# A fused attention and mixture-of-experts kernel: all four spans of the shared expert ahead of the routed blocks, and a last stage that only mixes

**Trace summary.** The page is one execution under the profiler, slowest core; times in us unless marked ns, Lnnn a source line. Parts: engine busy times, 40 slices in busy tenths (PEclk is TensorE's granted clock), DMA queues, the critical chain, the costliest instruction groups (busy, mean ns, idle before and its releaser), DMA issues.

```text
span 1578.2 us, 19243 instructions; the slowest of 8 cores (1547.0 to 1578.2 us)
## 1 busy us (share of the span) xinstructions
PE 1199.2 (76%) x6410; PEld 554.9 (35%) x6410; DVE 664.0 (42%) x1382; ACT 524.2 (33%) x562; POOL 247.6 (16%) x274
## 2 busy tenths in 40 slices
PE   0577888697642037867879999999999999678855
PEld 0232333232111013423435555555555555333322
DVE  4147587777855305553112222222222222115667
ACT  1147879778832023310111111111111121113122
POOL 4000000000000000000223333333333332112220
PEclk9799899898965567989989999999999999888988
DMA  9999999999999999799871272726713911968763
GB/s 243 146 108 109 105 113 109 121 118 120 118 119 121 123 176 243 266 167 169 183 254 43 65 269 65 248 92 230 265 55 132 403 56 38 302 246 291 254 227 133
DMA packets 59214, 262.05 MB, mean 166 GB/s; under 512 B 24782, under 2 KB 25166, under 8 KB 50640
## 3 DMA queue, kind: packets, MB, share of 16 engines
q0 software_dynamic: 38288, 176.72, 60.4%
q1 hardware_dynamic: 18528, 79.92, 13.7%
q10 hardware_dynamic: 2304, 4.20, 0.7%
HBM read 541.45 MB, written 114.82 MB: 416 GB/s over the span
## 4 chain that ended last, share of the span: by engine, by line
PE 57%; DVE 11%; DMA 9%; ACT 8%; issue 6%; another core or an unknown queue 5%; DVEq 4%; ACTq 0%; POOL 0%; SPq 0%; POOLq 0%
PE po L724 11%; PE pg L694 11%; PE pu L700 11%; DMA wbuf<-wb,idxw 4%; ACT arg L803 4%; PE psc L501 4%; PE po L663 4%; PE pq L474 3%; PE pg L645 3%; PE pq L485 2%; DMA wrtb<-wrt 2%; PE pu L652 2%; DVE arg L982 2%; PE pB L532 1%
## 5 line engine op out<-in xcount | busy, mean ns | idle before, releaser
L803 ACT ACTIVATE arg<-arg 128x2048 bf16<-128x2048 bf16 x128 | 237.6, 1900 | 47.7 <-DVE arg L982 47.3
L854 ACT ACTIVATE sg<-pg 128x384 bf16<-128x384 f32 (+1 forms) x161 | 91.8, 571 | 420.1 <-PE pg L694 259.6
L694 PE MATMUL pg<-wbuf,xT 128*128 128x512 bf16 (+1 forms) x936 | 207.3, 365 | 26.2 <-DMA wbuf<-wb,idxw 25.0
L387 POOL DMA_INDIRECT wbuf<-wb,idxw x148 | 146.4, 989 | 424.2 <-PE pu L700 226.9
L1369 DVE TENSOR_TENSOR hb<-sg,pu 128x512 bf16<-128x512 bf16 (+1 forms) x117 | 75.2, 643 | 316.8 <-PE pu L700 316.8
L501 PE MATMUL psc<-arg,vspb 128*16 128x512 bf16 x512 | 148.2, 420 | 77.3 <-ACT arg L803 76.9
L700 PE MATMUL pu<-wbuf,xT 128*128 128x512 bf16 (+1 forms) x936 | 204.5, 361 | 0.0
L724 PE MATMUL po<-wbuf,hT 128*128 128x512 bf16 x858 | 193.5, 382 | 7.8 <-DMA wbuf<-wb,idxw 7.8
L982 DVE TENSOR_TENSOR arg<-pjw,qw 128x2048 bf16<-128x2048 bf16 x128 | 154.6, 1223 | 48.0 <-PE psc L501 44.5
L861 ACT ACTIVATE yo<-po 128x512 f32<-128x512 f32 x94 | 55.9, 597 | 257.0 <-PE po L724 215.1
L645 PE MATMUL pg<-xmfm,wbuf 128*128 128x512 bf16 x352 | 89.1, 399 | 58.9 <-DMA wbuf<-wp 58.0
(11 more groups left out here) (177 smaller groups left out, 1079.4 us busy)
## 6 DMA issues: line engine op xcount, KB each, us to landing
wb<-wp POOLq DMA_DIRECT2D x12, 2048.0 KB, 284.0
eo_d<-yo SPq DMA_DIRECT2D x39, 512.0 KB
wb<-wp POOLq DMA_DIRECT2D x6, 2816.0 KB, 336.3
wbuf<-wp POOLq DMA_DIRECT2D x6, 2048.0 KB, 57.3
wb<-wp POOLq DMA_DIRECT2D x6, 1536.0 KB, 309.1
wbuf<-wp POOLq DMA_DIRECT2D x3, 2816.0 KB, 92.7
x<-x SPq DMA_DIRECT2D x4, 2048.0 KB, 23.1
x_d<-x SPq DMA_DIRECT2D x16, 512.0 KB, 131.6
```

Of the source, the lines that this page charges most:

```text
L387: e.indirect_dma_start(out=wbuf[b][:, PBASE[q]:PBASE[q] + PIECE[q]], out_offset=None, in_=d_wb[q][0:n * 128, :], in_offset=bass.IndirectOf ...
L694: r = e.matmul(pg[n % 2][:, 0:w], xT[j % 2][:, k * 128:(k + 1) * 128], wbuf[buf_of(j)][:, o:o + w], start=(k == 0), stop=(k == HC - 1))
L803: e.activation(arg[n % NARG][:], arg[n % NARG][:], AF.Tanh).then_inc(S["s_tanh"], 1)
```

**Starting point.**

- time, median of 3 runs: 1569.98 us (1569.46 to 1571.66)
- the profiled execution: 1579.92 us
- span of its slowest core (core 1): 1578.2 us
- spans of the eight cores: 1547.0 to 1578.2 us
- PE busy: 1199.2 us (76%)
- DVE busy: 664.0 us (42%)
- ACT busy: 524.2 us (33%)
- POOL busy: 247.6 us (16%)

**Task.**

```python
# attention part (one row): K = 16 neighbours, additive score
proj, q = pad(ln(x)) @ w2, ln(x) @ w1
weight  = softmax(tanh(proj[t + k] + q[t]) @ v)          # over the 16 k
x = x + ln(sum_k weight[t, k] * pad(ln(x))[t + k])
# feed-forward part: 8 routed experts, 2 for each token, and a shared one; I = 1408
xf = ln(x)
scores = softmax(xf @ w_router.T)
topk_w, topk_idx = top_k(scores, 2);  topk_w /= topk_w.sum() + 1e-20
y  = sum over the token's two experts of topk_w * ((silu(xf @ wg[e]) * (xf @ wu[e])) @ wd[e])
y += (silu(xf @ wg_s) * (xf @ wu_s)) @ wd_s              # the shared expert, every token
x  = x + ln(y)
```

**Modification.**

- Spans 2 and 3 of the shared expert move ahead of the steps, so that all four run in a row from one copy of the weights; the store of these weights and their second load go. All 16 tiles of `ysh` go through memory.
- Routing is done once for all 16 tiles instead of once for each span: 60 slots, one after each matmul group of the four spans, say what each engine does there. The normalization of the first four tiles moves into the end of the attention part.
- The two direct casts into the weight buffers keep their places behind the casts in memory; the one into the shared expert's buffer waits for span 3 instead of span 1. The sixth cast row has one semaphore for each piece.
- The last stage has no matmuls: it mixes the gathered rows with `ysh`, normalizes, adds `x2` and stores. Up to 15 tiles of `x2` and 8 of `ysh` are loaded ahead, in part while the last steps run. The square root is taken for groups of two tiles.

```diff
-N0 = 2 * IC
-N1 = N0 + 3 * NJ
-M0 = 8
+N0 = NSP * IC
+M0 = TT
 M1 = M0 + NJ
 XR = 6
 
-FORDER = [0, 1, 2, 3, 8, 9, 10, 11, 4, 5, 6, 7, 12, 13, 14, 15]
-FGROUPS = [(0, 4), (4, 8), (8, 12), (12, 15), (15, 16)]
+FGROUPS = [(0, 2), (2, 4), (4, 6), (6, 8), (8, 10), (10, 12), (12, 14), (14, 15), (15, 16)]
+NX2, NYS = 15, 8
...
+STAT_AT = {k: (6 + k,) for k in range(10)}
+ROOT_AT = {1: 1, 5: 2, 9: 3}
+XM_AT = {3: (4, 5), 4: (6, 7), 7: (8, 9), 8: (10, 11), 11: (12, 13), 12: (14, 15)}
+K_LOGITS, K_SOFT, K_FIRST, K_SECOND, K_WEIGHT, K_PLACE, K_TAB, K_PICK = 14, 14, 15, 16, 17, 18, 21, 28
+PAIR_AT = {19: range(0, 4), 20: range(4, 8), 23: range(8, 12), 24: range(12, 16),
+           25: range(16, 20), 26: range(20, 26), 27: range(26, 32)}
+NSLOT = 2 * (IC + 4)
...
+            def load_x2(f):
+                e.dma_start(out=x2t[f % NX2][:], in_=x2_tp[:, f, :]).then_inc(S[f"ld_f{f % NX2}"], 16)
+
+            def load_ysh(f):
+                e.dma_start(out=ysh[f % NYS][:], in_=ysh_tp[:, f, :]).then_inc(S[f"ld_h{f % NYS}"], 16)
+
+            def store_out(f):
+                e.wait_ge(S["v_out"], f + 1)
+                e.dma_start(out=out_tp[:, f, :], in_=yb[f % 8][:]).then_inc(S[f"st_o{f % 8}"], 16)
+
             for m in range(M1):
-                for q in {M0: (0, 1, 2), M0 + 1: (3,)}.get(m, ()):
+                for q in {M0 - 1: (0,), M0: (1, 2), M0 + 1: (3,)}.get(m, ()):
                     e.wait_ge(S[f"lw{q}_1"], 16)
                     store_weights(R_LAST, q, "st_l")
                 e.wait_ge(S["s_y"], 2 * (m + 1))
                 dst = ysh_tp[:, m, :] if m < M0 else eo_tp[:, block_of(m - M0), :]
                 e.dma_start(out=dst, in_=yo[m % 2][:]).then_inc(S[f"st_y{m % 2}"], 16)
-
-            e.wait_ge(S["t_o"], 2 * M1)
-            e.wait_ge(S["st_y0"], 16 * ((M1 + 1) // 2))
-            e.wait_ge(S["st_y1"], 16 * (M1 // 2))
-            e.wait_ge(S["st_x2"], 16 * TT)
-
...
+
+                    e.wait_ge(S["t_u"], N0)
+                    e.wait_ge(S["st_x2"], 16 * TT)
+                    for i in range(XR):
+                        e.wait_ge(S[f"st_xm{i}"], 16 * xm_uses(i))
+                    for f in range(8, NX2):
+                        load_x2(f)
+                if m == M1 - 3:
+
+                    e.wait_ge(S["t_o"], 2 * (m + 1))
+                    e.wait_ge(S["st_y0"], 16 * (M0 // 2))
+                    e.wait_ge(S["st_y1"], 16 * (M0 // 2))
+                    for f in range(8):
+                        load_ysh(f)
+                        load_x2(f)
+
             for f in range(TT):
-                e.wait_ge(S["v_out"], f + 1)
-                e.dma_start(out=out_tp[:, FORDER[f], :], in_=yb[f % 8][:]).then_inc(
-                    S[f"st_o{f % 8}"], 16)
-                if f + 6 < TT:
-                    load_x2(f + 6)
-                if f < 3:
-                    e.wait_ge(S["v_ya"], f + 2)
-                    load_ysh(f + 4)
-                if f == 6:
-                    e.wait_ge(S["v_ya"], 9)
-                    load_ysh(7)
+                if f + NYS < TT:
+                    e.wait_ge(S["v_ya"], f + 1)
+                    load_ysh(f + NYS)
+                for i in add_at(f):
+                    store_out(i)
+                if f == 3:
+                    load_x2(NX2)
+            for f in (TT - 2, TT - 1):
+                store_out(f)
...
                     cast(row, q)
-
-            def load_shared(q):
-                e.dma_start(out=wbuf[0][:, PBASE[q]:PBASE[q] + PIECE[q]],
-                            in_=d_wb[q][R_SHARED * 128:(R_SHARED + 1) * 128, :]).then_inc(
-                    S[f"ld_b{q}"], 16)
 
...
             e.wait_ge(S["t_u"], IC)
+            e.wait_ge(S["t_lg"], 1)
             for i in range(3):
                 r = e.memset(xs[i][:], 0.0)
             r.then_inc(S["v_xs0"], 1)
-            for q in range(3):
-                e.wait_ge(S["t_u"], (IC + 4, IC + 8, N0)[q])
-                e.wait_ge(S[f"st_s{q}"], 16)
-                cast_in(1, R_LAST, q, f"lw{q}_1")
             e.wait_ge(S["v_idx"], 1)
             e.wait_ge(S["v_xs0"], 1)
             for i in range(XR):
                 e.wait_ge(S[f"st_xm{i}"], 16 * xm_uses(i))
             for j in range(3):
                 gather(j)
+            for q in range(3):
+                e.wait_ge(S["t_u"], N0 - IC + min(4 * q + 4, IC))
+                cast_in(1, R_LAST, q, f"lw{q}_1")
             e.wait_ge(S["t_o"], 2 * M0)
-            e.wait_ge(S["st_s3"], 16)
             cast_in(1, R_LAST, 3, "lw3_1")
             e.wait_ge(S["v_tab"], 1)
             for s in range(NJ):
@@ -430,13 +433,6 @@
                     elif nxt is not None:
                         e.wait_ge(S["t_u"], N0 + 3 * s + q + 1)
                         load(nxt, q)
-                if s == NJ - 3:
-                    for q in range(3):
-                        e.wait_ge(S["t_u"], N0 + 3 * s + q + 1)
-                        load_shared(q)
-                if s == NJ - 2:
-                    e.wait_ge(S["t_o"], 2 * (M0 + s))
-                    load_shared(3)
             e.wait_ge(S["st_y0"], 16 * ((M1 + 1) // 2))
             e.wait_ge(S["st_y1"], 16 * (M1 // 2))
             for f in range(TT):
...
+                if m:
                     e.wait_ge(S["s_y"], 2 * (m - 1) + hh + 1)
-                elif m > M1:
-                    e.wait_ge(S["v_po"], m - M1)
-
-            def router(lo, hi):
-                for sp in range(lo, hi):
+
+            def xm_transpose(tau):
+                bank = ptx if tau % 2 == 0 else pthb
+                e.wait_ge(S["s_xm"], tau + 1)
+                if tau >= 2:
...
+            def logits():
+                e.wait_ge(S["v_xe"], TT)
+                for tau in range(TT):
+                    for k in range(HC):
...
+            def router():
+                for k in range(NSLOT):
+                    for tau in XM_AT.get(k - 1, ()):
+                        xm_transpose(tau)
+                    if k == K_LOGITS:
+                        logits()
+                    if k == K_WEIGHT:
+                        ranks()
+                    for n in PAIR_AT.get(k - 1, ()):
+                        pair(n)
+                    if k == K_PICK + 1:
+                        pick()
...
-            def shared(g, n0, m0, b, ld, slots):
-                wb = wbuf[b]
+
+            def shared(g, slots):
+                n0, m0, wb = g * IC, 4 * g, wbuf[1]
...
                     step(slots)
-                ld(3)
...
                 h_transpose(j, 1)
             h_transpose(NJ - 1, 2)
             down(NJ - 1)
-
-            none = iter(())
-            shared(2, N1, M1, 0, lambda q: e.wait_ge(S[f"ld_b{q}"], 16), none)
-            shared(3, N1 + IC, M1 + 4, 0, lambda q: None, none)
...
+            def router():
+                for k in range(NSLOT):
+                    if k - 1 in ROOT_AT:
+                        root3(ROOT_AT[k - 1])
+                    for tau in XM_AT.get(k, ()):
+                        norm3(tau)
+                    if k == K_SOFT + 1:
+                        e.wait_ge(S["v_lgm"], 1)
+                        e.activation(rt[:, 0:128], rt[:, 0:128], AF.Exp).then_inc(S["s_rexp"], 1)
+                    yield
+
             weights(NSP - 1)
...
                     silu(g * IC + ic, 512)
                     step(slots)
@@ -881,36 +885,13 @@
                 silu(N0 + 3 * j + 2, CH[2][1])
             evict(M0 + NJ - 1)
...
+            for n, (lo, hi) in enumerate(FGROUPS):
+                e.wait_ge(S["v_varf"], hi)
+                e.activation(fin["r"][:, lo:hi], fin["r"][:, lo:hi], AF.Sqrt).then_inc(S["s_sqrtf"], 1)
+                e.wait_ge(S["v_afff"], n + 1)
+                for f in range(lo, hi):
+                    e.activation(yb[f % 8][:], yb[f % 8][:], AF.Identity, bias=fin["a"][:, f:f + 1],
+                                 scale=fin["r"][:, f:f + 1]).then_inc(S["s_norm"], 1)
...
                     spread(g + 1)
+                stats3(g - (TT - 4))
                 stats2(g)
+            variance3(0)
             variance("2", TT - 4, TT)
+            affine3(0)
...
+            def router():
+                for k in range(NSLOT):
+                    if k - 1 in ROOT_AT:
+                        affine3(ROOT_AT[k - 1])
+                    for tau in STAT_AT.get(k, ()):
+                        stats3(tau)
+                    if k in ROOT_AT:
+                        variance3(ROOT_AT[k])
+                    for tau in XM_AT.get(k - 1, ()):
+                        take_xt(tau)
+                    if k == K_SOFT:
+                        soft()
+                    if k == K_FIRST:
+                        first()
+                    if k == K_SECOND:
+                        second()
+                    if k == K_WEIGHT:
+                        shares()
+                    if k == K_PLACE:
+                        place()
+                    if k == K_TAB:
+                        e.wait_ge(S["ld_iota"], 16)
```

(237 more changed lines are left out.)

187 lines of the change are left out of this document (40 added, 147 removed), and 4 rows, old and new, of the table SEMS.

**Effect.** The kernel now needs 1.4% more time.

The changed kernel takes 1592.62 us (median; 1569.72 for the kernel before, run beside it). The ratio is 1.0145, with a 95% interval of 1.0125 to 1.0164: 23 us slower. One of its four runs took 1724.64 us, with the cores of one die at a granted clock of 0.78 to 0.79 in place of 0.89; it is in the median of 1592.62 and not in the ratio. The profiled execution took 1592.82 us, and its slowest core, core 6, has a span of 1591.1 us.

The account below looks back on a forecast made before the run. TensorE was taken to bound the spans and steps, VectorE's work the last stage. Steps starting 75 us later, less 10 in the steps and 45 in the last stage, gave 20 us slower, taken as 17: 1587 us, range 1563 to 1607.

Parts of the forecast that it names:

- The steps start about 75 us later: Stage ahead of the steps: two more spans add 115 us, about 40 us is recovered, so the steps start about 75 later.
- The missing store of the shared weights is part of those 40 us: Ahead of the steps: routing in slots and no store of shared weights beside the casts should recover about 40 us.
- The steps gain 10 us by the missing second load: Steps: without the shared weights' second load, queued ahead of the last block's weights, 10 us come off; 602 us of matmuls stay.
- The last stage takes 126 us: Last stage: 16 tiles at 6.4 us, 102 us, after about 18 for last store and first gather, and 6 at the end.
- The last stage gains 45 us as its matmuls leave: Last stage: from 171 us to 126, 45 less, as it loses its matmuls but nothing covers VectorE any more.
- The sum of 20 us less 3 for the start-up: Whole kernel: 75 - 10 - 45 = 20 us slower; some start-up may be recovered beyond that, so 17.
- The way to a faster kernel: Slots remove nearly all idle time; steps start only 55 us later, gain 15, tail 53 less: about 1557 us; chance 0.18 faster.

**Why the prediction was right.**

The forecast was 1587 us, slower by 17, in a range of 1563 to 1607; the kernel takes 1592.6 us, slower by 23 (ratio 1.0145, interval 1.0125 to 1.0164).

**The main cause.** Two spans of the shared expert, 115 us of matmuls at the full clock, moved from a place where most of their time was covered to one where nothing covers them. Before, they ran in the last stage beside the mixing of the output tiles, TensorE and VectorE taking turns in its chain of waits: with most of these matmuls left out there, the stage fell only from 170.9 to 152.4 us, by 18.5 (mean of the eight cores), since VectorE's work filled most of the time they left. Ahead of the steps no long VectorE work runs beside them: spans 2 and 3 hold core 6 from 724.4 to 847.0 us, 122.6 us, with TensorE busy for 115.7 of 123; with most of their matmuls left out there, the stage fell by 68.6 us, down to a floor set by row stores and weight loads. The whole stage from the first shared to the first routed matmul grew from 191.9 to 273.1 us. What the change gets for that, 50.2 us in the last stage and 8.9 in the steps, is 22 us too little. The forecast priced both places this way, the new one at the matmuls' full time less recovered idle time, the old one by VectorE's work, and that is why it was right. Some luck is in the total: the stage ahead of the steps grew by 6 us more than forecast and the last one shrank by 5 more.

The Trainium skill says in "Perfetto Trace Analysis", section "Optimization Strategy", that where the most-contended engine changes over time, interleaving those regimes may improve performance. The runs here agree: 18.5 us for 115 us of matmuls is the price while they run beside VectorE's mixing, and the change undoes that.

**Point by point:**

- *The steps start about 75 us later.* Right in size: the stage grew by 81.2 us. The prediction added 115 and took off 40 for stalls; 34 came off. On the slowest cores TensorE's idle time in the stage fell from 51.3 us to 25.1, and its busy time grew by 105.2 us for the 115, with a granted clock of 0.96 in place of 0.87. The 34 us come from the first two spans, which took 193 us on the slowest core before and 151.5 after, and 8 us of that went again to spans 2 and 3 (122.6 us for 115). The routing beside the first two is now done once, in slots, and the wait of TensorE for the one-hot pairs on VectorE fell from 25.9 us to 2.2, most of the idle time that went. That the slots did this is read from the traces; no run took them away.
- *The missing store of the shared weights is part of those 40 us.* Wrong as a saving against the kernel before, where no stall hung on it. Taken out of the kernel before, beside its load, the store changes this stage by 0.5 us (190.8 to 190.3). Put back into the changed kernel it costs 40 us (273.1 to 313.3), since the first row store then lands 49.6 us after its issue and TensorE waits for its buffer. So its absence removed no stall that was there, but the new order depends on it: with the store kept, the stage would have grown by 121 us (191.9 to 313.3), and nothing of the 40 would have been recovered.
- *The steps gain 10 us by the missing second load.* Right: with that load alone left out of the kernel before, the steps went from 624.5 to 613.9 us; in the changed kernel they take 615.6. Its own early loads of `x2` and `ysh` during the last steps may be what keeps it 1.7 us above; that wasn't tried.
- *The last stage takes 126 us: 6.4 us for each tile, 18 before the first, 6 at the end.* Right: 123.9 us on the slowest core, 120.7 in the mean. Its first mix starts 16.9 us after the last matmul's end (1484.12 less 1467.23), the rest takes 107.0 us where 108 were forecast, and VectorE is busy for 89.8 us, where 89 were forecast. That VectorE sets it was shown only in part: with one of two mixing instructions left out, 22 us of its work, the stage fell by 13.5 us to 107.2, and two waits of 21 and 23 us for gathers came up. The gathers are the next limit, 13.5 us under the stage's length. The prediction said nothing of them behind the first tile.
- *The last stage gains 45 us as its matmuls leave.* The size is right (50.2), the reason only partly. Left out alone, the matmuls gave 18.5 of it. The other 31.7 us come with the new form of the stage: no products of the shared expert on VectorE (14.4 us of them were left in the run without the matmuls), no table loads for silu in between, square roots in other groups, and `ysh` and `x2` loaded ahead. These four were not told apart.
- *The sum of 20 us less 3 for the start-up.* Nothing supports the 3: the shared expert's first matmul came at 570 us after the change and at 567 to 573 in three variants of the kernel before. The sum without it is nearer to the 23 measured.

**The side the time did not end on.** The way to a faster kernel was that the slots remove nearly all idle time ahead of the steps, which would then start 55 us later, with 15 us gained in the steps and 53 in the last stage. The last stage came near that (50.2), the steps gained 8.9, and the start fell short: 81.2 us. TensorE still stood idle for 25.1 of the 275 us on the slowest core, about the 26 us between 55 and 81. Of these, 18 lie in spans 0 and 1, beside the routing, where the chain has a wait of 25.5 us for the store of normalized rows, and 7 in spans 2 and 3, where it has one of 11.3 us for a row store.

**What to carry to other kernels.**

Before moving work out of a stage that two engines share, leave it out where it stands and look how much the stage shrinks: here 18.5 us for 115 us of matmuls, though they made up some 62 us of the stage's chain of waits. What else leaves with it has to be priced as well, here 31.7 us more. At the new place, where no other long work ran beside it, the moved work took its full length and some more, 122.6 us. A store that costs nothing in one order can cost 40 us in another, when short stores that free a buffer are issued behind it in the same queue while other transfers run.

**What the runs showed of the hardware that was not expected.**

- A 512 KB store behind weight stores of 8.65 MB in the SyncE queue took 49.6 us, where the same stores ahead of the steps in the changed kernel have a median of 2.6 us (of those whose landing the trace has); casts issued by GpSimd ran on the DMA engines at the same time. The Trainium skill, "DMA: Bandwidth & Descriptors", section "Queues, rings and completion order", says that each DMA engine consumes the descriptors of a ring in order. The trace agrees as far as it goes: the last weight store landed at 672.8 us, the row store behind it at 688.7.
- A store of the same weights from the same queue left the length of that stage unchanged in the kernel before (0.5 us) though the DMA engines were busy for 0.92 of it: there a busy DMA share did not say that a transfer costs time.
